# Sandwich of a Mamba mixer and a feed-forward with product-key experts: the orders of all four engines rearranged, work of VectorE carried into the next group, and a new program for the last two groups

### Which function is being tuned?

```python
x = x + layernorm(attn(layernorm(x)))      # attn(h) = h + mamba3(rmsnorm(h))
x = x + layernorm(ffn(layernorm(x)))       # ffn(h) = dense(h) + experts(h)

# mamba3: in_proj -> z, xbc, dt; causal conv of 4 taps + silu on xbc; per chunk of 128 tokens, 8 heads:
scores  = einsum('bclhg,bcshg->bchls', Cc, Bc) * decay * dt
Y_intra = einsum('bchls,bcshp->bclhp', scores, Xc)
S       = einsum('bcshg,bcshp->bchgp', Bc * w, Xc)         # carried by the scan H = dlast * H + S
Y_inter = einsum('bclhg,bchgp->bclhp', Cc * exp(cum), Hprev)
y = rmsnorm((Y_intra + Y_inter + D_skip * Xc) * silu(z)) @ out_proj_w.T

# ffn: q = h @ W_q; per token and 4 heads the top 8 of 64 x 64 key sums choose experts out of 1024
w       = silu(einsum('btd,bthkd->bthk', h, down_embed[idx]) * softmax(scores))
experts = einsum('bthk,bthkd->btd', w, up_embed[idx])
dense   = silu(h @ W_up.T) @ W_down.T
```

### What does the change do?

Each engine's `do_group` gets another order. On VectorE, `mixer_gate(g, 1)`, `mixer_step(g, 1)`, `tail_sum(g)` and masks and products of heads 2 and 3 of chunk 0 go from the end of a group to the start of the next, where they stand with g - 1 in g's place; on GpSimd the second decay, `mixer_root_y`, `tail_root3`, `collect(.., 0, 1)` and `weigh(.., 1, 0)` go there too, and on ScalarE the second square and the second copy of yT. TensorE has the same calls in each group as before, in another order: among others `ffn_down(f, 0)` stands between the first two pairs, `ffn_A(e, 0)` between `mixer_Yi(g, 0)` and `mixer_X(g, 1)`, `mixer_S(g, 0)` ahead of the second `mixer_rows`, and `mixer_yT(g, 0)` behind `mixer_Yn(g, 1)`. Waits for semaphores are added in `mixer_parts`, `mixer_state`, `ffn_times` and `ffn_A`. In `ending` the heads of (f, 1) are added by GpSimd (`collect`), those of (e, 0) by VectorE (the new `ffn_add`), both followed by transposes, those of (e, 1) still by TensorE but head by head; `ffn_down(e, ..)` and `ffn_out(e, ..)` go to the bank yb in place of f0. The hunks of ScalarE and of GpSimd's ending, which only carry this out, are left out below.

```diff
@@ -516,6 +517,7 @@
 def mixer_parts(g):
+    pool.wait_ge(cum_sb.sem, cum_sb.at(g))
     if later(g):
         pool.wait_ge(rows_ps.sem, rows_ps.at(g - 1, 2 * CH - 1))
...
@@ -665,53 +667,61 @@
 def do_group(g, e, f, n):
     a, b, c = g is not None, e is not None, f is not None
+
+    if b:
+        mixer_root_y(e)
+        mixer_decay(e, 1)
+    if c:
+        collect(f, 0, 1)
+        weigh(f, 1, 0)
+        collect(f, 0, 2)
+    if b:
+        tail_root3(e)
     if a:
         mixer_dt_abs(g)
+    if c:
+        weigh(f, 1, 1)
     if b:
         tail_root4(e)
     if c:
-        weigh(f, 1, 1, 2, 3)
-        collect(f, 0, 2, 3)
+        weigh(f, 1, 2, 3)
     if a:
         mixer_dt(g)
+    if c:
+        collect(f, 0, 3)
+    if b:
+        ffn_args(e, 0)
+    if a:
         mixer_keep(g)
     if c:
-        collect(f, 1, 1, 2, 3)
+        collect(f, 1, 1, 2)
+    if b:
+        ffn_args(e, 1)
+    if c:
+        collect(f, 1, 3)
     if a:
         mixer_cum(g)
         mixer_parts(g)
-    if b:
-        ffn_args(e, 0)
-    if a:
-        mixer_head(g)
-    if b:
-        ffn_args(e, 1)
     if n is not None:
         mixer_norm(n)
+    if a:
+        mixer_head(g)
+    if b:
+        weigh(e, 0, 0)
+        pool.wait_ge(rden_done.sem, rden_done.at(e))
+    if c:
+        ffn_root(f)
+    if b:
+        weigh(e, 0, 1)
+    if a:
+        mixer_scale(g, 0)
+        mixer_decay(g, 0)
+    if b:
+        weigh(e, 0, 2, 3)
+    if a:
+        mixer_scale(g, 1)
+    if n is not None:
         mixer_halo(n)
-    if b:
-        pool.wait_ge(rden_done.sem, rden_done.at(e))
-    if a:
-        mixer_scale(g, 0)
-    if b:
-        weigh(e, 0, 0)
-    if a:
-        mixer_decay(g, 0)
-    if b:
-        weigh(e, 0, 1, 2, 3)
-    if a:
-        mixer_scale(g, 1)
-        mixer_decay(g, 1)
-    if c:
-        ffn_root(f)
-    if a:
...
@@ -1204,6 +1241,7 @@
 def mixer_state(g, c):
     dve.wait_ge(Yi_ps.sem, Yi_ps.at(g, c))
+    dve.wait_ge(ecum_done.sem, ecum_done.at(g))
...
+        dve.wait_ge(last_added, c + 1)
+    else:
+        dve.wait_ge(head_added, c * (RH - 2) + h - 1)
+    V.tensor_tensor(first, first, Em[:, c * RH + h].rearrange("p a b -> p (a b)"), ALU.add)\
+        .then_inc(heads_added if h == RH - 1 else head_added, 1)
+
+def ffn_stats(e, sums=f0):
     dve.wait_ge(f_ps.sem, f_ps.at(e))
     for c in range(CH):
-        V.bn_stats(fst[:, c, :], f0[:, c * D:(c + 1) * D]).then_inc(own_dve, own.one())
...
@@ -1367,74 +1417,82 @@
 def do_group(g, e, f, n):
     a, b, c = g is not None, e is not None, f is not None
-    def conv(*js):
-        for j in js:
-            if a:
-                mixer_conv(g, j)
-
-    conv(0)
+    if b:
+        mixer_gate(e, 1)
+    if c:
+        ffn_mask(f, 0, 2, 3)
+        ffn_times(f, 0, 2)
+    if b:
+        mixer_step(e, 1)
+        tail_sum(e)
+    if c:
+        ffn_times(f, 0, 3)
+    if a:
+        mixer_conv(g, 0)
     if b:
         tail_residual(e)
-    conv(1)
+    if a:
+        mixer_conv(g, 1)
     if a and not later(g):
         fold(loaded_z, 0, INNER)
     if c:
+        ffn_mask(f, 1, 0)
+    if a:
+        mixer_conv(g, 2)
+        mixer_conv(g, 3)
+    if c:
+        ffn_times(f, 1, 0)
+        ffn_mask(f, 1, 1, 2, 3)
+        ffn_times(f, 1, 1)
         ffn_last(f, 1)
-        ffn_mask(f, 1, 0)
-    conv(2, 3)
-    if c:
-        ffn_times(f, 1, 0)
-        for h in range(1, RH):
-            ffn_mask(f, 1, h)
-            ffn_times(f, 1, h)
-    conv(4, 5, 6)
+    if a:
+        mixer_conv(g, 4)
     if b:
         ffn_best(e, 0)
-    conv(7, 8, 9)
+    if a:
+        mixer_conv(g, 5)
+    if c:
+        ffn_times(f, 1, 2)
+    if a:
+        mixer_conv(g, 6)
+    if b:
+        ffn_best(e, 1)
+    if c:
+        ffn_times(f, 1, 3)
+    if a:
+        mixer_conv(g, 7)
+        mixer_conv(g, 8)
+    if n is not None:
+        mixer_stats(n)
+    if a:
+        mixer_conv(g, 9)
     if a and not later(g):
         fold_out()
     if b:
-        ffn_best(e, 1)
-    if n is not None:
-        mixer_stats(n)
-    if b:
         ffn_choose(e)
+    if c:
+        ffn_stats(f)
+    if b:
+        ffn_mask(e, 0, 0)
     if a:
         mixer_state(g, 0)
+    if b:
+        ffn_mask(e, 0, 1)
+    if a:
         mixer_scores(g, 0)
+        mixer_step(g, 0)
+    if b:
+        ffn_times(e, 0, 0)
+        ffn_times(e, 0, 1)
+    if a:
+        mixer_gate(g, 0)
     if b:
         ffn_last(e, 0)
-        ffn_mask(e, 0, 0)
-    if a:
-        mixer_gate(g, 0)
-    if c:
-        ffn_stats(f)
-    if a:
-        mixer_step(g, 0)
-    if b:
-        ffn_times(e, 0, 0)
     if a:
         mixer_scores(g, 1)
-    if b:
-        ffn_mask(e, 0, 1)
-    if a:
         mixer_state(g, 1)
-    if b:
-        ffn_times(e, 0, 1)
-    if a:
-        mixer_gate(g, 1)
-        mixer_step(g, 1)
-    if b:
-        ffn_mask(e, 0, 2)
-        ffn_mask(e, 0, 3)
     if c:
         ffn_store(f)
-    if b:
-        ffn_times(e, 0, 2)
-    if a:
-        tail_sum(g)
-    if b:
-        ffn_times(e, 0, 3)
     dve.wait_ge(own_dve, own.n)
     dve.sem_clear(own_dve)
     own.restart()
...
     last.then_inc(out_part.sem if c == 0 else f_ps.sem, 1)
 def do_group(g, e, f, n):
     a, b, c = g is not None, e is not None, f is not None
-    def pairs(*js):
-        for j in js:
-            if a:
-                mixer_pair(g, j)
-
     if a and not later(g):
         pe.wait_ge(folded, 2)
-    pairs(0, 1)
+    if a:
+        mixer_pair(g, 0)
+    if c:
+        ffn_down(f, 0)
+    if a:
+        mixer_pair(g, 1)
     if a and not later(g):
         pe.wait_ge(folded, 4)
     if a:
         mixer_dt(g)
+        mixer_pair(g, 2)
     if c:
         ffn_A(f, 1)
-    pairs(2)
-    if c:
-        ffn_down(f, 0)
-    pairs(3)
-    if b:
-        tail_h2T(e, g)
+    if a:
+        mixer_pair(g, 3)
     if c:
         ffn_down(f, 1)
     if a and not later(g):
         pe.wait_ge(folded, 6)
     if a:
         mixer_z(g, 0)
+    if b:
+        tail_h2T(e, g)
+    if a:
         mixer_z(g, 1)
     if a and not later(g):
         search_weights()
     if b:
         ffn_sim(e, 0)
-    pairs(4)
+    if a:
+        mixer_pair(g, 4)
     if b:
         ffn_sim(e, 1)
-    pairs(5)
+    if a:
+        mixer_pair(g, 5)
     if b:
         ffn_up(e, 0)
+    if a:
+        mixer_pair(g, 6)
+    if b:
+        ffn_up(e, 1)
     if c:
         ffn_WT(f, 0, f if e is None else e)
-    pairs(6)
-    if b:
-        ffn_up(e, 1)
-    pairs(7)
+    if a:
+        mixer_pair(g, 7)
+        mixer_pair(g, 8)
     if c:
         ffn_out(f, 0)
     if a:
         mixer_cum(g, e)
-    pairs(8)
+        mixer_pair(g, 9)
     if b:
         ffn_up(e, 2, g)
-    pairs(9)
+    if c:
+        ffn_WT(f, 1, None)
     if b:
         ffn_up(e, 3)
-    if c:
-        ffn_WT(f, 1, None)
-    if b:
-        ffn_A(e, 0)
+    if a:
+        mixer_rows(g, 0, f)
+    if c:
+        ffn_out(f, 1)
     if a:
         mixer_X(g, 0)
-        mixer_rows(g, 0, f)
-    if c:
-        ffn_out(f, 1)
-    if a:
-        mixer_B(g, 0)
-        mixer_Yi(g, 0)
     if n is not None:
         mixer_hT(n, e)
     if a:
+        mixer_Yi(g, 0)
+    if b:
+        ffn_A(e, 0)
+    if a:
+        mixer_X(g, 1)
+        mixer_B(g, 0)
         mixer_scores(g, 0)
-        mixer_X(g, 1)
+        mixer_S(g, 0)
         mixer_rows(g, 1, f)
         mixer_Yn(g, 0, e, n)
-        mixer_S(g, 0)
         mixer_B(g, 1)
+        mixer_Yi(g, 1)
         mixer_scores(g, 1)
-        mixer_Yi(g, 1)
+        mixer_Yn(g, 1, e, n)
         mixer_yT(g, 0)
-        mixer_Yn(g, 1, e, n)
         mixer_S(g, 1)
         mixer_yT(g, 1)
         mixer_out(g, 0)
...
@@ -1861,46 +1946,58 @@
 with pe.Fori(3, NG - 1) as g:
     do_group(g, g - 1, g - 2, g + 1)
 do_group(NG - 1, NG - 2, NG - 3, None)
-def ffn_sum(e, c, before, added):
-
+def ffn_sum(e, c, h, before):
+
+    flat = Em[:, c * RH + h].rearrange("p a b -> p (a b)")
+    pe.wait_ge(Zs_done.sem, Zs_done.at(e, c * RH + h))
+    if h == 0:
+        pe.wait_ge(last_added, c + 1)
+        for q in range(2):
+            pe.wait_ge(WT_sb.sem, WT_sb.at(*before[q]))
+    for i in range(ET):
+        last = mm(pairb[i // 4][:, i % 4 * P:(i % 4 + 1) * P], flat[:, i * P:(i + 1) * P], ident[:],
+                  start=h == 0 and i % 4 == 0, stop=h == RH - 1 and i % 4 == 3)
+        if h == RH - 1 and i % 4 == 3:
+            last.then_inc(WT_ps.sem, 1)
+
+def ffn_WT_added(e, c, before):
+    pe.wait_ge(heads_added, c + 1)
+    first = Em[:, c * RH].rearrange("p a b -> p (a b)")
     for q in range(2):
         pe.wait_ge(WT_sb.sem, WT_sb.at(*before[q]))
-    for h in range(RH):
-        flat = Em[:, c * RH + h].rearrange("p a b -> p (a b)")
-        pe.wait_ge(Zs_done.sem, Zs_done.at(e, c * RH + h))
-        if h == 1:
-            pe.wait_ge(last_added, added)
-        for i in range(ET):
-            last = mm(pairb[i // 4][:, i % 4 * P:(i % 4 + 1) * P], flat[:, i * P:(i + 1) * P], ident[:],
```

(125 more changed lines are left out.)

195 lines of the change are left out of this document (104 added, 91 removed).

### What did one profiled run look like?

How to read it: one execution, slowest core, us unless ns; L and a number is a source line. 1 busy time by engine, 2 the same in 40 slices (tenths; PEclk the granted TensorE clock), 3 DMA queues, 4 the chain that set the end, 5 groups by cost and what they waited for, 6 DMA issues and landing times. The chain is left out here.

```text
span 2653.1 us, 58377 instructions
## 1 busy us (share of the span) xinstructions
PE 2526.0 (95%) x18728; PEld 2020.1 (76%) x18728; DVE 2261.6 (85%) x5390; ACT 1741.8 (66%) x3687; POOL 2177.9 (82%) x3127
## 2 busy tenths in 40 slices
PE   6899999999999999999999999999999999999988
PEld 4677777777877777877777877777777777777757
DVE  5689888899888898888998888998888998888974
ACT  5566667666667666666666666676666676666643
POOL 4478888888888888888888888888888888888873
PEclk9999999999999999999999999999999999999999
DMA  4000000000000000000000000000000000000000
GB/s 142 9 9 13 13 4 8 12 12 12 12 4 8 12 12 12 12 3 9 12 12 12 9 3 12 12 12 12 6 6 12 12 12 12 4 8 12 9 5 9
DMA packets 28861, 34.34 MB, mean 13 GB/s; under 512 B 2704, under 2 KB 27280, under 8 KB 28240
## 3 DMA queue, kind: packets, MB, share of 16 engines
q1 hardware_dynamic: 28816, 33.77, 4.0%
HBM read 25.37 MB, written 8.39 MB: 13 GB/s over the span
## 5 line engine op out<-in xcount | busy, mean ns | idle before, releaser
L1184 DVE SCALAR_TENSOR_TENSOR acc<-bank,cw,acc 128x253 f32<-128x253 f32 x1920 | 767.7, 471 | 165.4 <-ACT acc L835 165.4
L1541 PE MATMUL bank<-hT,w_in 128*128 128x256 f32 x2560 | 605.9, 382 | 9.5 <-DVE acc L1184 8.8
L1541 PEld LDWEIGHTS bank<-hT,w_in 128*128 128x128 f32 x2560 | 482.1, 191 | 121.2 <-issue 45.2
L643 POOL TENSOR_TENSOR Em<-ee 128x1024 f32<-128x1024 f32 x256 | 558.3, 2201 | 7.5 <-issue 7.5
L1339 DVE SCALAR_TENSOR_TENSOR Em<-Em,p 128x1024 f32<-128x1024 f32 x256 | 439.0, 1725 | 15.8 <-POOL Em L643 15.8
L970 ACT ACTIVATE Em<-Em,rden 128x1024 f32<-128x1024 f32 x256 | 292.7, 1144 | 155.3 <-DVE Em L1348 155.3
L835 ACT ACTIVATE acc<-bank,cb,cw 128x253 f32<-128x253 f32 x640 | 323.8, 559 | 0.0
L658 POOL TENSOR_TENSOR W<-W,Em 128x1024 f32<-128x1024 f32 x122 | 315.1, 2582 | 7.7 <-POOL ee L628 0.2
L1348 DVE TENSOR_TENSOR Em<-Em,products 128x1024 f32<-128x1024 f32 x252 | 305.2, 1211 | 3.3
L1730 PE MATMUL bank<-h2T,w_up 128*128 128x256 f32 x1024 | 242.1, 379 | 1.4 <-ACT hid L948 1.4
L1764 PE MATMUL bank<-w_ue,WT 128*128 128x256 f32 x1024 | 235.0, 383 | 4.9 <-ACT WT L980 4.9
(11 more groups left out here) (208 smaller groups left out, 4919.7 us busy)
## 6 DMA issues: line engine op xcount, KB each, us to landing
x_in<-x_dram SPq DMA_DIRECT2D x32, 256.0 KB, 2.7
x_res<-x_dram SPq DMA_DIRECT2D x32, 256.0 KB, 2.7
out_dram<-f SPq DMA_DIRECT2D x32, 256.0 KB, 2.2
w_in<-in_wT_dram SPq DMA_DIRECT2D x1, 1544.0 KB, 8.7
w_in<-in_wT_dram SPq DMA_DIRECT2D x1, 1024.0 KB, 5.3
w_up<-upT_dram SPq DMA_DIRECT2D x1, 1024.0 KB, 13.5
w_de<-down_eT_dram SPq DMA_DIRECT2D x1, 1024.0 KB, 15.5
w_down<-downT_dram SPq DMA_DIRECT2D x1, 1024.0 KB, 17.5
```

The source lines that it names most:

```text
L643: nc.gpsimd.tensor_tensor(Em[:, k], bc(ee[:, k, 0:XD], 2, KEYS), bc(ee[:, k, XD:XD + KEYS], 1, XD), ALU.mult).then_inc(E_done.sem, 1)
L1184: ins = V.scalar_tensor_tensor(acc[:, r, a, TAPS - 1:], ps[:, a * TOK + k:(a + 1) * TOK - TAPS + 1 + k], cw[:, t, k:k + 1], acc[:, r, a, T ...
L1541: last = mm(ring[j % 2][:, a * TOK:(a + 1) * TOK], w_in[:, k, at:at + P], hT[:, k, :], start=k == 0, stop=k == DK - 1)
```

### How long did it take before?

| what | value |
|---|---|
| time, median of 3 runs (lowest, highest) | 2657.8 us (2655.65, 2658.4) |
| profiled execution: its time, its span, mean granted TensorE clock | 2654.83 us, 2653.1 us, 0.993 |
| busy over the span: PE, PEld, DVE, ACT, POOL | 95%, 76%, 85%, 66%, 82% |
| 2360 to 2440 us (80.00 us): PE, DVE, ACT, POOL busy | 77.67, 70.51, 54.13, 68.70 us |
| 1000 to 1160 us (160.00 us): PE, DVE, ACT, POOL busy | 155.33, 141.01, 108.25, 137.40 us |
| 1000 to 1161 us, PE L1745 (transposes of W), 40 instructions | 5.2 us busy |
| 1000 to 1161 us, PE L1764 (`ffn_out`), 64 instructions | 14.6 us busy |
| whole span, POOL: Em product L643, first addition into W and later ones L658, mean | 2201, 2360, 2582 ns |
| whole span, DVE: mask L1339, product L1348, one tap L1184, mean | 1725, 1211, 471 ns |
| ending, PE waits for DVE Em (L1715), for ACT WT (L1764), for ACT hn (L1695) | 3.7, 4.9, 2.8 us, once each |

### What was predicted before the run?

TensorE was taken to bound the loop, busy 77.67 of 80.00 us. From 2657.8 us, 38 for the loop and 14 for the ending gave 2606; with handovers at risk, 2612 us was likeliest, range 2588 to 2654.

### Did it help?

New time over old: 0.9844, so faster.

The kernel after the change took 2615.76 us (median of 4 runs, 2614.2 to 2617.46), the kernel before beside it 2658.06 us: a ratio of 0.9844, 95% interval 0.9832 to 0.9857, 42.3 us less. The other 4.0 us of the 42.3 are spread between executions: the profiled one of before took 2654.83 us, 3.2 less than its median, that of after 2616.56 us, 0.8 more than its median.

The account below looks back on a forecast made before the run.

Parts of the forecast that it names:

- TensorE sets the pace and at most 2.33 us a group can be had: Loop: TensorE is busy 77.67 of 80.00 us, so an order leaving its work unchanged gains at most 2.33 us a group.
- The waits for yv, Xw and Ldec go, the one for Btok stays: Group's end: TensorE's new order puts work under waits of 1.0, 0.65 and 0.3 us; Btok's 0.25 us stays.
- The loop's 1.3 us a group: Loop: waits removed, less an allowance for a new one, leave some 1.3 us a group, 38 us over 29 groups.
- Each wait was priced at its full length: Group's end: yv, Xw and Ldec waits counted as gains at 1.0, 0.65 and 0.3 us a group.
- 6 us for handovers that turn into waits: Loop: one of many handovers may become a wait in every group, so 2612 us was forecast instead of 2606.
- New waits, allowed for with 0.4 us at the second Yn: Loop: the second Yn may newly wait, its mask product having little in front of it; 0.4 us allowed.
- GpSimd too late, the way to a slower kernel: Loop: GpSimd late for Xw or W, TensorE 1 us more a group, about 2673 us; slower by over 0.2%: 0.12.
- The ending and the fill, 14 us together: Last groups: cheaper sums and earlier work, against three VectorE additions and waits in the fill, counted as 14 us gained.
- Two of three sums of heads: Ending, TensorE: two sums, each like 64 instructions of 7.14 us, become eight transposes, about 1 us each; 12 us off.
- The three additions on VectorE: Ending: three additions on VectorE count against the gain, some 4 us.
- four silus that end at 2618.9 us: Ending: taken as the last silu; down-projection and most of the third sum, formerly behind it, can now run before it.
- The fill: First groups: waits there count against the ending's gain, with no size of their own.

### Why was the prediction right in its size, and partly wrong in its reasons?

Forecast were 2612 us, with a range of 2588 to 2654; 2615.76 us were measured, 42.3 less than the kernel before beside it. The sum behind the forecast was 38 us from the loop and 14 us from the last two groups, in which new waits in the first groups (the fill) were already counted off without a size; 6 us were held back for handovers that might go wrong. That makes 46 us. The profiled executions show 30.4 us from the loop, 13.6 us from the end and 5.8 us lost in the first three groups, together 38.3 us. That the sum came so close is in part luck: by the traces its terms fell short by 13.8 us where 6 were held back, an addition was wrong on the side that helped (below), and 4.0 of the 42.3 us are only the spread between executions.

**The main cause.** In each group of the kernel before, TensorE, busy 77.7 of 80.0 us, waited 1.00 us for the second gate (`mixer_gate(g, 1)`, with which VectorE finishes the yv that TensorE transposes) and 0.65 us for the second Xw (the input that GpSimd makes for `mixer_S(g, 1)`), because VectorE ran an expert product and GpSimd three expert weightings ahead of them. The change moves that product ahead of the first gate, and leaves only two weightings ahead of the second Xw (GpSimd then waits 1.9 us for its own input instead of being late). In the kernel after, both waits are gone and a group takes 78.95 instead of 80.01 us. A small set of edits of the kernel before shows the mechanism. With the gate alone moved ahead of the product (and the silu behind the copy of yT) the kernel took 4.9 us more, with gate, second Xw and TensorE's second Yn moved 15.0 us less, with `ffn_A(f, 1)`, the product with the expert weights at the start of the next group, later as well 29.8 us less, and with `ffn_A(f, 1)` alone later 0.6 us less (no difference). The four edits together give a group of 79.02 us, which is 0.99 of the change's 1.05 us. They reach it by a slightly different path: they keep waits of 0.35 us for yv and 0.25 us for Ldec that the change removes, and lack those of 0.7 us that it adds. Each kernel was compared with the kernel before on the same chip. The rest of the rearrangement was not tried piece by piece.

**TensorE sets the pace and at most 2.33 us a group can be had: right.** After the change it is still busy 77.9 of 78.95 us. VectorE and GpSimd only matter by what they hand over late.

**The waits for yv, Xw and Ldec go, the one for Btok stays: right, by a reason that the runs do not bear out for yv.** The prediction gave the credit to TensorE's order, in which the second transposes stand behind more work. With only the second Yn and the first transposes exchanged on TensorE the time was the same (ratio 1.0003, 0.9993 to 1.0012) and the wait for yv stayed at 1.0 us: the gate started when VectorE's product ended, whatever TensorE did. Wrong was also the place of the Xw wait, which the prediction put at the first S; it stood at the second, behind the second Yn. For Ldec, which now has `ffn_A(e, 0)` and other work in front of it, TensorE's order may well be the reason; it was not tested.

**The loop's 1.3 us a group: a slip in the addition, and then a smaller gain.** The waits named as going are 1.0, 0.65 and 0.3 us; less the 0.4 us allowed for a new one, that is 1.55 us, not 1.3, or 45 us over 29 groups instead of 38. Measured were 1.05 us and 30.4 us.

**Each wait was priced at its full length: wrong.** VectorE's last product of chunk 0 ended in the kernel before at about the moment at which `ffn_A(f, 1)`, which overwrites the bank that this product reads, started (1116.31 and 1116.36 us). That is a second limit with no wait to show for it. With the gate alone moved, the wait for yv fell by 0.6 us and a wait of 0.9 us appeared at `ffn_A`. The prediction's 6 us for handovers that turn into waits named no place. The change avoids this one twice over. VectorE has less to do behind its second gate, as the product of the second head stands ahead of both gates, and its last product ends 7.09 us behind the start of the output projection (1103.17 us); and `ffn_A` starts 12.66 us behind that start:

```profile
1109.07 1.19 DVE L1387 TENSOR_TENSOR Em<-Em,products 128x1024 f32<-128x1024 f32 x1
```

```profile
1115.83 3.60 PE L1795 MATMUL products<-w_de,h2T 128*128 128x512 f32 x8
```

In the kernel before `ffn_A` started 7.37 us behind the projection (1116.36 and 1108.99 us), and in the kernel with gate, Xw and Yn moved the product ended 8.45 us behind it (1109.80 and 1101.35 us). At its old place `ffn_A` would thus have found its product done 0.3 us before, by an estimate from these rows. So the later `ffn_A` is shown to be needed with the small edits, and is not shown to be needed in the change.

**New waits, allowed for with 0.4 us at the second Yn: mis-sized, and at another place.** There is none at the second Yn. There are 0.55 us for `cum_parts` at the first `mixer_rows`, which now comes ahead of `mixer_X`, 0.16 us at the second, and about 0.3 us more spent within the pairs (17.8 us a group from start to start, instead of 17.5).

**GpSimd too late, the way to a slower kernel: seen only in that wait.** The waits of GpSimd moved (1.9 us a group for Xt, 1.8 for the sum of squares, 1.5 for silu), but Xw and, in the loop, W are in time. The 1.5 us for silu lie ahead of the additions and of `cum_parts` in GpSimd's order, so they may be what makes `cum_parts` late; this was not tested.

**The ending and the fill, 14 us together: 7.8 by the traces.** The end by itself gave 13.6 us. From the start of the last output projection on, or from where it would start without its wait, TensorE was busy 82.3 of 104.1 us before and 68.7 of 90.5 after: all of the gain is busy time of TensorE, and its idle time is the same 21.8 us. Two of three sums of heads, 7.3 us each, became transposes of 2.0 and 1.1 us, 11.6 us less where the prediction had 12. The three additions on VectorE took 5.1 us instead of 4. The prediction also took four silus that end at 2618.9 us for the last ones; the last silu of the kernel before ends at 2635.9 us. The new wait of 6.9 us for the last gate, behind two masks and a product on VectorE,

```profile
2522.64 4.55 DVE L1377 SCALAR_TENSOR_TENSOR Em<-Em,p 128x1024 f32<-128x1024 f32 x2
2527.12 1.21 DVE L1387 TENSOR_TENSOR Em<-Em,products 128x1024 f32<-128x1024 f32 x1
2528.25 0.68 DVE L1260 TENSOR_TENSOR yv<-yv,bank 128x512 f32<-128x512 f32 x1
```

was not foreseen, but costs nothing that an exchange of these lines could bring back: with the gate first the kernel took 2619.3 us. VectorE is busy 67.5 of the last 90.5 us and still has the masks and products to do, in whatever order. How much each part of the new ending gave was not measured.

**The fill was named, but no size was given: 5.8 us.** Nearly all of it arises in the first group, whose output projection starts at 81.77 instead of 76.46 us. TensorE's listed waits up to there are 27.2 us instead of 24.8, and for the same work it shows 54.6 instead of 51.7 us of busy time, at a mean granted clock of 0.87 instead of 0.93. So under half of the 5.3 us is waiting, and the rest is longer busy time, at the lower clock. The largest new waits of the kernel after, first 90 us, are

```profile
PE bank L1661 <- POOL cum_parts L536: 3.3, 1, 3.3
PE bank L1638 <- DVE acc L1221: 3.2, 1, 3.2
PE bank L1674 <- issue: 2.5, 1, 2.5
```

where the kernel before has 2.9 us for Ldec, 2.6 for xbcT and 2.2 for acc. In the first group there is no expert work between the steps of the mixer, so that steps which the new order brings closer together wait for each other; this is argued from the trace and was not run. The four small edits do not cause it: with them the projection of the third group starts at 224.22 us, 4.7 us earlier than in the kernel before.

### What carries over to other kernels?

In a loop of engines with fixed orders a wait can be worth less than its length, as here, where the next place at which the same two engines meet had no slack. Before moving work ahead, look for a handover where the one ends just as the other starts, and either give the consumer there a later place or the producer less to do in front of it. Here the engine to reorder was not the one that waited: look at what the releaser was doing when its own input was there. One edit that gave nothing alone and three that gave 15 us gave 30 together, so an order is tried as a whole. The price in the first passes is a term of its own, and it includes matmuls that run at a lower granted clock.

### What did the runs show of the hardware?

The masks of VectorE took 1725 ns on average before and 1413 after, with the same tiles (shortest, median and longest 1273, 1564, 2920 ns before, and 1250, 1277, 3357 after), while its products, which read one input from a bank of PSUM (the matmul results), took 1186 to 1223 ns before and 1185 to 1226 after. In a group VectorE's busy time fell from 70.5 to 65.5 us with the same work: chiefly 3.0 us by the masks, 2.0 by the sum with the residual (`x`) and 0.5 by the second step of the gates. The Trainium skill, page "SBUF — State Buffer", section "Who interferes with whom", says that a VectorE instruction with two inputs in SBUF contends with a GpSimd instruction that reads SBUF; the trace agrees, as the mask has two such inputs (its tile twice) and the product one, and it is the mask that stretches: the one at 1103.46 us in the kernel before, beside GpSimd's Xdt and Xw, took 1.93 us. The second Xw beside it took 1.91 us, and 1.05 in the kernel after, so the interference may have a share in the wait of 0.65 us. The loop's gain does not need VectorE's shorter work: the kernel with the four edits has VectorE busy 69.4 us a group and reaches 79.02 us all the same.

ScalarE loads a function table (ACT_TABLE_LOAD in the trace) more often in the new order, 190 loads of 1283 ns instead of 132, 74 us more work in all. Of TensorE's listed waits in the loop only one names ScalarE, the 0.25 us for Btok, and it is as long as before.

A stop of TensorE of 0.1 to 0.2 us counts as busy in the page of the profile. Its matmuls of 128 x 256 follow each other every 0.216 us, though each is listed with 380 ns. In the kernel before one pair of 8 matmuls is listed with 1.99 us where the others have 1.89, without a wait, and the next call starts 1.83 instead of 1.73 us behind it. So starts, not busy shares, tell whether an order runs without gaps.
